# Token attention: values as the stationary operand, four units in a batch, the result transposed back

## The chip, the cores and the metric

One core of a Trainium2 chip runs the whole program. The metric is device time of one execution in microseconds (us), lower is better. Engines are named as the profile names them: PE (TensorE matmul), PEld (its weight loads), DVE (VectorE), ACT (ScalarE), POOL (GpSimd), SP (the DMA queue's engine).

## What is computed

The reference is a chain of four blocks on a batch of 4. The change touches the first block only, which runs together with the second in one loop.

```
# block 1 (tokens): ecg, pcg = x[..., 0], x[..., 1]; 512 tokens, 64 channels, keys of 8
qkv_ecg_intra = attn(ecg w1, ecg w2, ecg w3)   # softmax(q k^T / sqrt(8)) v
qkv_ecg_inter = attn(ecg w4, pcg w5, pcg w6)
ecg_out = qkv_ecg_inter + alpha * qkv_ecg_intra
qkv_pcg_intra = attn(pcg w7, pcg w8, pcg w9)
qkv_pcg_inter = attn(pcg w10, ecg w11, ecg w12)
pcg_out = qkv_pcg_inter + gamma * qkv_pcg_intra
h = concat(ecg_out, pcg_out)                   # 512 x 128 per image
# block 2 (text): 4 transformer layers on 77 tokens, 128 wide, 8 heads
# block 3: linear attention over the 589 rows, block 4: attention, gate, 8 experts
```

## The kernel before

The first loop has four turns. Turn `t` does the token attention of image `t` and text layer `t` for all four texts. Token attention is cut into 16 units: unit `n` is one tile of 128 queries (`i = n // 4`) with one of four heads (`a = n % 4`; 0 and 1 are the intra and inter head of the ecg half, 2 and 3 of the pcg half). In iteration `n` of 0 to 17, each engine's `first_loop_turn` issues, in an order written out by hand:

- PE: scores of unit `n` (`tok_scores`, L632, into bank `n % 2`), pieces of the text layer at fixed iterations (the `AT_...` lists), the transposes of unit `n-1`'s probabilities (`tok_turn`, L602 with `prob`), and the values of unit `n-2` (`tok_values`, L651).
- DVE: the row maximum of unit `n` (`tok_max`, L1123), a drain, the reciprocal of unit `n-1`'s sum (`tok_rsum`, L1127), text pieces, and the scaled output of unit `n-2` (`tok_out`, L1135 for the intra head, L1138 for the inter head, which adds the two).
- ACT: the exponential of unit `n` (`tok_exp`, L1616), text pieces, and the copy of unit `n-1`'s transposed probabilities out of PSUM (`tok_probT`, L1621).

In `tok_values` the stationary side is a 128x128 piece of `probT`, the moving side the 128 value columns of both heads of a pair, of which 64 are used. Four matmuls accumulate over the four key tiles; a matmul in fp32 stands in the trace as two instructions, so a unit has eight.

```
pe.wait_ge(S["probT_ready"], nth(b, UNITS, n + 1))
pe.wait_ge(S["out_done"], nth(b, UNITS, n + 1))
for j in range(TT):
    mm = pe.matmul(ps[:, BANK_O, 0:2 * CH], probT[:, n % 2, j * P:(j + 1) * P], v_tok[:, j, ...], ...)
```

Text pieces that the prediction names: `normalise` (L1153), its transposes, the scaling into `hT` (L1163), the key, query and value projections (L666, L668, L671), `tv` (L1178), the text transposes L602 with `ts` and their copies `tpT` (L1630), the output projection (L720), the up projection (L727), the down projection (L734), and `txt_residual` with `norm_stats` (L1203, L1143, L1146), which starts the next layer. Iterations 4 to 9 hold the text attention, 11 the output projection, 15 to 17 the text MLP.

At a turn's end PE runs the up projection, the next image's query and key projection (L613), the values of unit 15 and the down projection; the next turn opens with the value projection (L620, waits for `out_done`, since it uses bank 3 too). After the loop PE waits for `seq_tok`, transposes weights, ACT copies them (L1686) and then normalises the image rows for block 3 (L1695), for which it needs POOL's `deviations`, released by `stat_tok`.

Of the kernel before, what the change touches and what calls it, by code (L numbers as in the profile page):

```python
# [21 lines left out]
P = 128  # L22
# [39 lines left out]
def fusion_kernel(nc, A, out):  # L62
    ctx = ExitStack()
    with ctx:
# [98 lines left out]
        probT = sb1("probT", [P, 2, TOK])  # L163
# [3 lines left out]
        intra = sb1("intra", [P, 2, CH])  # L167
# [115 lines left out]
        for n in ("""const_pool x_loaded qk_weights qk_repeated qk_high params txt_ids txt_embed params_later setup_psum setup_done  # L283
                  proj_full xT_ready q_ready k_ready va_ready vb_ready
                  score_full max_ready prob_ready probT_full probT_ready out_full out_done
# [21 lines left out]
        AT_SPLIT = 14  # L307
        HALF = HEADS * TXT // 2
# [5 lines left out]
        BANKS_UP = [5, 6, 7, 4]  # L314

# [134 lines left out]
        def _(pool):  # L450
# [73 lines left out]
            with pool.Fori(0, LAYERS) as l:  # L524
                pool.wait_ge(S["tx_norm"], nth(l, 2, 1))
                add_bias(pool, bo_r, l)
                rstd_txt(l, 2)
                pool.wait_ge(S["tx_norm"], nth(l, 2, 2))
                add_bias(pool, b2_r, l)

                pool.wait_ge(S["e_high"], nth(l, 1, 1))
                experts = bass.ds(2 * l, 2)
                pool.tensor_tensor(w1_l[:, experts, :], w1_raw[:, :, :], w1_h[:, experts, :].bitcast(F32), ALU.subtract).then_inc(S["e_split"], 1)

                pool.wait_ge(S["stat_tok"], nth(l, 1, 1))
                tiles = bass.ds(l * TILES, TT)
                deviations(tiles, TT)
                rstd_txt(l, 3)
# [61 lines left out]
        def _(pe):  # L600
# [14 lines left out]
            def tok_project_v(b):  # L615
                pe.wait_ge(S["out_done"], nth(b, UNITS, 1))
                for half in range(2):
                    for t in range(2):
                        tile_ = 2 * half + t
                        mm = pe.matmul(ps[:, BANK_V + half, t * 256:(t + 1) * 256], xT[:, tile_ * P:(tile_ + 1) * P],  # L620
                                       w_tv[:, :], start=True, stop=True)
                    mm.then_inc(S["proj_full"], 1)

            def tok_scores(b, n):
                i, a = divmod(n, 4)
# [19 lines left out]
            def tok_values(b, n):  # L645

                a = n % 4
                pe.wait_ge(S["probT_ready"], nth(b, UNITS, n + 1))
                pe.wait_ge(S["out_done"], nth(b, UNITS, n + 1))
                for j in range(TT):  # L650
                    mm = pe.matmul(ps[:, BANK_O, 0:2 * CH], probT[:, n % 2, j * P:(j + 1) * P],  # L651
                                   v_tok[:, j, a // 2 * 2 * CH:(a // 2 + 1) * 2 * CH], start=(j == 0), stop=(j == TT - 1))
                mm.then_inc(S["out_full"], 1)
# [84 lines left out]
            def first_loop_turn(t, last=False):  # L738

                tok_project_v(t)  # L740
                for n in range(UNITS + 2):
# [24 lines left out]
                    if n >= 2:  # L766
                        tok_values(t, n - 2)
# [4 lines left out]
                    if n == AT_DOWN:  # L772
                        txt_down(t)

# [326 lines left out]
        def _(dve):  # L1101
# [8 lines left out]
            dve.sem_inc(S["out_done"], 1)  # L1110
            dve.sem_inc(S["lin_free"], 2)
# [13 lines left out]
            def tok_rsum(b, n):  # L1125
                dve.wait_ge(S["prob_ready"], nth(b, UNITS, n + 1))
                dve.reciprocal(rsum[:, n:n + 1], psum_e[:, n:n + 1])  # L1127

            def tok_out(b, n):
                i, a = divmod(n, 4)  # L1130
                s = a // 2
                dve.wait_ge(S["out_full"], nth(b, UNITS, n + 1))
                o = ps[:, BANK_O, a % 2 * CH:(a % 2 + 1) * CH]
                if a % 2 == 0:
                    dve.tensor_scalar(intra[:, s, :], o, rsum[:, n:n + 1], mix[:, s:s + 1], ALU.mult, ALU.mult).then_inc(S["out_done"], 1)  # L1135
                else:
                    dst = seq[:, bass.ds(b * TILES + i, 1), s * CH:(s + 1) * CH]
                    dve.scalar_tensor_tensor(dst, o.unsqueeze(1), rsum[:, n:n + 1], intra[:, s, :].unsqueeze(1), ALU.mult, ALU.add).then_inc(S["out_done"], 1)  # L1138
# [71 lines left out]
            def first_loop_turn(t, last=False):  # L1210
                for n in range(UNITS + 2):
                    if n < UNITS:
                        tok_max(t, n)
                    if n == AT_NORM1:
                        normalise(t, 1)
                    dve.drain()
                    if 1 <= n <= UNITS:
                        tok_rsum(t, n - 1)
# [24 lines left out]
                    if n >= 2:  # L1243
                        tok_out(t, n - 2)
                    if AT_NORM2 <= n < AT_NORM2 + 2:
                        normalise_part(t, 2, n - AT_NORM2)
                    if n >= 8 and n % TT == 0:
                        seq_stats(t, n // TT - 2)
                dve.drain().then_inc(S["seq_tok"], 1)
                seq_stats(t, TT - 1)  # L1250
# [5 lines left out]
                txt_residual(t, "tx_f2", 2)  # L1256
                norm_stats(t, 3)
# [24 lines left out]
            norm_stats(0, 1)  # L1282
            with dve.Fori(0, BATCH - 1) as t:
                first_loop_turn(t)
# [325 lines left out]
        def _(act):  # L1610
# [8 lines left out]
            def tok_probT(b, n):  # L1619
                act.wait_ge(S["probT_full"], nth(b, UNITS, n + 1))  # L1620
                act.activation(probT[:, n % 2, :], ps[:, BANK_T, :], ACT.Copy).then_inc(S["probT_ready"], 1)  # L1621
# [26 lines left out]
            def first_loop_turn(t, last=False):  # L1648
# [196 lines left out]
```

## Time and profile before

| | us |
|---|---|
| runs shown (3) | 762.92, 767.12, 767.73; median 767.12 |
| the profiled execution | 764.5 |
| its span, first to last instruction | 762.7 |

The first loop stands at about 22 to 265 us of the span. The trace gives each instruction's start and duration; the text below calls a row by its start time. In the timeline view `xN` merges N instructions that stand next to each other; in brackets is the idle time before, and who ended it.

### The profile page before, as it was taken

Reading aid. Unit: us, or ns where it says so; the run is one execution under the profiler, and the core shown is the slowest. Engines: PE = TensorE matmul, PEld = TensorE weight load, DVE = VectorE, ACT = ScalarE, POOL = GpSimd, SP = SyncE. Lnnn points to the kernel's source line nnn. Section 1 sums busy time; section 2 is a strip of 40 time slices with the busy share of each in tenths; the row PEclk is TensorE's granted clock in tenths of the full one; section 3 lists DMA queues with packets and bytes.
Section 4 is the critical chain, followed back from the end, with each engine's and each line's share of the span. In section 5 each row is a group of like instructions: output and inputs, shape, how many; then the busy total and the mean of one; then the engine's idle time right before and its main releaser. Section 6 shows DMA issues by size and latency. Waiting matters only on the chain.

```text
span 762.7 us, 13617 instructions
## 1 busy us (share of the span) xinstructions
PE 683.0 (90%) x4371; PEld 533.2 (70%) x4371; DVE 504.0 (66%) x1175; ACT 414.2 (54%) x867; POOL 110.8 (15%) x151
## 2 busy tenths in 40 slices
PE   2999999899899968988996697689999999999997
PEld 1677778778778735764784385448788888888896
DVE  3666576576576575547546565666477777778786
ACT  1455555655555463144114256235487777778775
POOL 5102201300300311112106501520100000000000
PEclk9999999999999988999898699679899999999999
DMA  3200200200150000000000000000052111111110
GB/s 78 78 2 5 76 3 3 69 10 3 54 162 2 1 0 1 2 1 0 0 0 9 1 1 2 0 0 0 0 127 72 55 50 56 46 59 40 33 32 10
DMA packets 25586, 21.83 MB, mean 29 GB/s; under 512 B 3766, under 2 KB 19516, under 8 KB 25551
## 3 DMA queue, kind: packets, MB, share of 16 engines
q1 hardware_dynamic: 25423, 21.23, 9.8%
q8 instruction: 19, 0.31, 0.2%
q0 software_dynamic: 128, 0.16, 0.1%
q14 instruction: 16, 0.13, 0.1%
HBM read 19.94 MB, written 1.28 MB: 28 GB/s over the span
## 4 chain that ended last, share of the span: by engine, by line
PE 73%; DVE 9%; issue 6%; ACT 4%; DVEq 3%; POOL 2%; POOLq 1%; SPq 1%; ACTq 0%; DMA 0%
PE ps L1063 14%; PE ps L1072 13%; PE ps L602 7%; PE ps L651 5%; PE ps L966 4%; PE ps L995 4%; PE ps L840 3%; PE ps L705 3%; PE ps L857 2%; POOL ssr L585 2%; PE ps L835 2%; PE ps L734 2%; PE ps L682 2%; PE ps L823 2%; PE ps L880 1%
## 5 line engine op out<-in xcount | busy, mean ns | idle before, releaser
L1818 ACT ACTIVATE hid<-ps,vcol_f 128x512 f32<-128x512 f32 (+1 forms) x160 | 107.2, 675 | 43.0 <-PE ps L1063 42.9
L1564 DVE TENSOR_TENSOR hid_l<-hid,hid_h 128x512 fp32r<-128x512 f32 (+1 forms) x160 | 103.3, 648 | 35.5 <-ACT hid_h L1820 32.1
L1820 ACT ACTIVATE hid_h<-ps,vcol_f 128x512 fp32r<-128x512 f32 (+1 forms) x120 | 80.6, 672 | 0.0
L1616 ACT ACTIVATE prob<-ps,nmax 128x512 f32<-128x512 f32 x64 | 44.0, 688 | 54.2 <-DVE nmax L1123 51.9
L651 PE MATMUL ps<-v_tok,probT 128*128 128x128 f32 x512 | 71.3, 285 | 0.6 <-DVE seq L1138 0.4
L651 PEld LDWEIGHTS ps<-v_tok,probT 128*128 128x128 f32 x512 | 65.9, 200 | 3.0 <-issue 2.9
L1063 PE MATMUL ps<-y_h,w_h 128*128 (+2 forms) x160 | 61.3, 383 | 0.0
L1063 PE MATMUL ps<-y_l,w_h 128*128 (+2 forms) x160 | 60.9, 381 | 0.0
L1063 PE MATMUL ps<-y_h,w_l 128*128 (+2 forms) x160 | 60.8, 380 | 0.0
L1072 PE MATMUL ps<-hid_h,w_l 128*128 128x512 f32 (+1 forms) x160 | 59.7, 373 | 0.0
L1072 PE MATMUL ps<-hid_l,w_h 128*128 128x512 f32 (+1 forms) x160 | 59.6, 372 | 0.0
L1072 PE MATMUL ps<-hid_h,w_h 128*128 128x512 f32 (+1 forms) x160 | 59.5, 372 | 0.0
L602 PE MATMUL ps<-ident,prob 128*128 128x128 f32 x256 | 41.7, 288 | 11.8 <-ACT prob L1616 7.4
L1123 DVE TENSOR_REDUCE nmax<-ps 128x1 f32<-128x512 f32 x64 | 43.9, 686 | 11.9 <-PE ps L632 10.5
L1743 ACT ACTIVATE lo<-ps 128x512 f32<-128x512 f32 (+1 forms) x20 | 11.3, 564 | 72.5 <-PE ps L840 72.5
L1755 ACT ACTIVATE fp<-ps,fnm 128x512 f32<-128x512 f32 (+4 forms) x40 | 22.9, 573 | 38.6 <-DVE fnm L1449 38.2
L602 PEld LDWEIGHTS ps<-ident,prob 128*128 128x128 f32 x256 | 29.6, 148 | 17.9 <-ACT prob L1616 14.9
L1621 ACT ACTIVATE probT<-ps 128x512 f32<-128x512 f32 x64 | 38.0, 594 | 7.0 <-PE ps L602 6.6
L966 PE MATMUL ps<-fk,fq 128*128 128x512 f32 (+5 forms) x96 | 36.8, 485 | 4.0 <-DVE fq L1497 4.0
L1449 DVE TENSOR_REDUCE fnm<-ps 128x1 f32<-128x512 f32 (+4 forms) x40 | 21.9, 546 | 24.1 <-PE ps L969 23.9
L995 PE MATMUL ps<-fpT,qkv 128*128 128x128 f32 (+2 forms) x240 | 34.9, 282 | 1.9 <-ACT foT L1778 1.7
L1063 PEld LDWEIGHTS ps<-y_h,w_h 128*128 128x128 f32 x160 | 30.7, 192 | 6.5 <-ACT hid_h L1820 1.2
(269 smaller groups left out, 1438.8 us busy)
## 6 DMA issues: line engine op xcount, KB each, us to landing
gate_b<-gimg_d SPq DMA_DIRECT2D x32, 256.0 KB, 3.2
w<-in_L_txt_W SPq DMA_DIRECT2D x8, 256.0 KB, 2.8
w_raw<-in_L_ffn_W SPq DMA_DIRECT2D x8, 256.0 KB, 3.6
w_e<-in_L_ffn_W SPq DMA_DIRECT2D x8, 256.0 KB, 4.7
gate_b<-gtxt_d SPq DMA_DIRECT2D x8, 154.0 KB, 3.0
x_in<-in_x SPq DMA_DIRECT2D x4, 256.0 KB, 3.9
out<-seq SPq DMA_DIRECT2D x4, 256.0 KB
w_k<-in_L_txt_Wk SPq DMA_DIRECT2D x4, 64.0 KB, 1.8
```

The source lines that it names most:

```text
L602: return pe.transpose(dst, src, ident[0:rows_in, 0:rows_in])
L651: mm = pe.matmul(ps[:, BANK_O, 0:2 * CH], probT[:, n % 2, j * P:(j + 1) * P], v_tok[:, j, a // 2 * 2 * CH:(a // 2 + 1) * 2 * CH], start=(j ...
L966: pe.matmul(ps[0:r, 4 * s + c // 512, 0:w], lhsT, fk[:, s, c:c + w], start=True, stop=False, skip_group_check=True)
L995: mm = pe.matmul(ps[:, 4 * s + 3, h * P:h * P + r], qkv[0:c, s, j, 2 * D:3 * D], fpT[0:c, s, j * r:(j + 1) * r], start=(j == 0), stop=(j = ...
L1063: mm = pe.matmul(ps[:, n % 4, 0:width], w[:, e, f * P:(f + 1) * P], y[:, cols], start=(k == 0), stop=(k == 2))
L1072: mm = pe.matmul(ps[:, 4 + (e + 1) % 2, 0:width], w[:, e * EK + f, :], h[:, e % 2, f, 0:width], start=(f == 0 and k == 0), stop=(f == EK - ...
L1123: dve.tensor_reduce(nmax[:, n:n + 1], ps[:, n % 2, :], AX.X, ALU.max, negate=True).then_inc(S["max_ready"], 1)
L1564: dve.tensor_tensor(hid_l[:, e % 2, f, 0:width], hid[:, n % 4, 0:width], hid_h[:, e % 2, f, 0:width].bitcast(F32), ALU.subtract).then_inc( ...
L1616: act.activation(prob[:, n % 2, :], ps[:, n % 2, :], ACT.Exp, bias=nmax[:, n:n + 1], accum_out=psum_e[:, n:n + 1]).then_inc(S["prob_ready" ...
L1621: act.activation(probT[:, n % 2, :], ps[:, BANK_T, :], ACT.Copy).then_inc(S["probT_ready"], 1)
L1818: op = act.activation(hid[:, n % 4, 0:width], ps[:, n % 4, 0:width], ACT.Gelu_apprx_tanh, bias=bias)
L1820: op = act.activation(hid_h[:, e % 2, f, 0:width], ps[:, n % 4, 0:width], ACT.Gelu_apprx_tanh, bias=bias)
```

## The change

The values become the stationary operand (128x64) and the transposed probabilities of two query tiles the moving one (128x256). Four units form a batch: two heads (`h`) by two query tiles (`i`). Head `h` writes output rows `64h` to `64h+63` of bank 3. The result is channels by queries, so ACT copies it to `oT`, PE transposes it back in two 128x128 pieces, and DVE scales and adds. Values are issued at iterations 5, 6, 9, 10, 13, 14 (two key tiles each) and 17 (all four); the copies and back transposes at 7, 11, 15 and at the turn's end. `tok_rsum` and the drain of each iteration go. The maxima of units 0 and 1 are issued at the end of the turn before; `txt_residual` and `norm_stats` of the turn's end move ahead of `seq_tok`, the image statistics behind the two maxima.

```diff
+        BATCHES = UNITS // 4
+        AT_BATCH_VALUES = [[5, 5, 6, 6], [9, 9, 10, 10], [13, 13, 14, 14], [17, 17, 17, 17]]
+        AT_BATCH_BACK = [7, 11, 15]
+        AT_BATCH_OUT = [8, 12, 16]
+        def unit(n):
+            batch, m = divmod(n, 4)
+            return 2 * (batch // 2) + m % 2, 2 * (batch % 2) + m // 2
...
+            def tok_batch_values(b, k, j):
+                if j == 0:
+                    pe.wait_ge(S["probT_ready"], nth(b, UNITS, 4 * k + 4))
+                    pe.wait_ge(S["out_done"], nth(b, BATCHES, k + 1))
+                for h in range(2):
+                    a = 2 * (k // 2) + h
+                    mm = pe.matmul(ps[h * CH:(h + 1) * CH, BANK_O, 0:2 * P], v_tok[:, j, a * CH:(a + 1) * CH], probT[:, k % 2, h, j, :],
+                                   start=(j == 0), stop=(j == TT - 1))
+                if j == TT - 1:
+                    mm.then_inc(S["batch_done"], 1)
+            def tok_turn_back(b, k):
+                pe.wait_ge(S["oT_ready"], nth(b, BATCHES, k + 1))
+                for i in range(2):
+                    mm = transpose(ps[:, BANK_O, (2 + i) * P:(3 + i) * P], oT[:, i * P:(i + 1) * P], P)
                 mm.then_inc(S["out_full"], 1)
...
+            def tok_out(b, k):
+                s, i0, units_ = k // 2, 2 * (k % 2), slice(4 * k, 4 * k + 4)
+                dve.wait_ge(S["prob_ready"], nth(b, UNITS, 4 * k + 4))
+                dve.reciprocal(rsum[:, units_], psum_e[:, units_])
+                dve.drain()
+                intra = rsum[:, units_].rearrange("p (i a) -> p i a", a=2)[:, :, 0]
+                dve.tensor_scalar(intra, intra, mix[:, s:s + 1], None, ALU.mult)
+                dve.drain()
+                dve.wait_ge(S["out_full"], nth(b, BATCHES, k + 1))
+                dve.tensor_tensor(parts[:, :, :, :], ps[:, BANK_O, 2 * P:4 * P]..., rsum[:, units_]..., ALU.mult).then_inc(S["out_done"], 1)
+                dve.drain()
+                dve.tensor_tensor(seq[:, bass.ds(b * TILES + i0, 2), s * CH:(s + 1) * CH], parts[:, :, 0, :], parts[:, :, 1, :], ALU.add)
...
+            def tok_oT(b, k):
+                act.wait_ge(S["batch_done"], nth(b, BATCHES, k + 3))
+                act.activation(oT[:, :], ps[:, BANK_O, 0:2 * P], ACT.Copy).then_inc(S["oT_ready"], 1)
```

On ACT `tok_oT` stands behind `tok_exp` of the same iteration and ahead of `tok_probT`. On POOL `rstd_txt(l, 3)` moves ahead of the wait for `stat_tok`.

PE from iteration 10 to the scores of iteration 12, before (`ident,prob` is the transposing of probabilities, `v_tok,probT` the values, `w_o,cT` the text output projection):

```order
L632 MATMUL ps<-kT,qT 128x512
L602 MATMUL ps<-ident,tctx 128x77 x4
L635 REGISTER_ALU
L602 MATMUL ps<-ident,prob 128x128 x4
L651 MATMUL ps<-v_tok,probT 128x128 x4
L632 MATMUL ps<-kT,qT 128x512
L720 MATMUL ps<-w_o,cT 77x128 x4
L635 REGISTER_ALU
L602 MATMUL ps<-ident,prob 128x128 x4
L651 MATMUL ps<-v_tok,probT 128x128 x4
L632 MATMUL ps<-kT,qT 128x512
```

And after:

```order
L643 MATMUL ps<-kT,qT 128x512
L612 MATMUL ps<-ident,tctx 128x77 x4
L646 REGISTER_ALU
L612 MATMUL ps<-ident,prob 128x128 x4
L662 MATMUL ps<-probT,v_tok 64x256 x4
L643 MATMUL ps<-kT,qT 128x512
L738 MATMUL ps<-w_o,cT 77x128 x4
L646 REGISTER_ALU
L612 MATMUL ps<-ident,prob 128x128 x4
L612 MATMUL ps<-ident,oT 128x128 x2
L643 MATMUL ps<-kT,qT 128x512
```

Iteration 10 holds half a batch in the place of one unit's values; iteration 11 holds the two back transposes in that place.

PE at the turn's end, before, from the transposes of the next image (`x_in`) over the up projection (`hT,w`) and the next query and key projection (`xT,w_qk`) to the down projection (`w,gact`) and the loop's branch:

```order
L602 MATMUL ps<-ident,x_in 128x128 x4
L602 MATMUL ps<-ident,prob 128x128 x4
L651 MATMUL ps<-v_tok,probT 128x128 x4
L727 MATMUL ps<-hT,w 128x308 x4
L611 REGISTER_ALU
L613 MATMUL ps<-xT,w_qk 128x512 x2
L651 MATMUL ps<-v_tok,probT 128x128 x4
L734 MATMUL ps<-w,gact 77x128 x16
```

And after:

```order
L612 MATMUL ps<-ident,x_in 128x128 x4
L612 MATMUL ps<-ident,prob 128x128 x4
L745 MATMUL ps<-hT,w 128x308 x4
L621 REGISTER_ALU
L623 MATMUL ps<-xT,w_qk 128x512 x2
L662 MATMUL ps<-probT,v_tok 64x256 x8
L752 MATMUL ps<-w,gact 77x128 x16
L612 MATMUL ps<-ident,oT 128x128 x2
```

One unit's values leave the place ahead of the up projection; a whole batch stands ahead of the down projection, and its back transposes behind it.

DVE over the branch into the next turn, before, from the last unit's output to the normalising of the next text layer (`mv` and `st` are the image statistics, `tx_st` and `tx_mv` the text's):

```order
L1138 SCALAR_TENSOR_TENSOR seq<-ps,rsum,intra 128x64
L1208 BN_STATS st<-seq 128x6
L1253 BN_AGGR mv<-st 128x2 x4
L1255 ISA
L1255 COPY mv_l<-mv 128x8
L1203 TENSOR_TENSOR tx<-ps,tx_res 77x512
L1143 BN_STATS tx_st<-tx 77x6 x4
L1146 BN_AGGR tx_mv<-tx_st 77x2 x4
L1283 REGISTER_ALU
L1283 COMPARE_AND_BRANCH
L1123 TENSOR_REDUCE nmax<-ps 128x1 x2
L1153 TENSOR_SCALAR tx_n<-tx,tx_mv,tx_rs 77x128 x4
```

And after, to the loop's branch, behind which the normalising stands:

```order
L1158 TENSOR_TENSOR parts<-ps,rsum 128x256
L1162 ISA
L1162 TENSOR_TENSOR seq<-parts 128x2x64
L1227 TENSOR_TENSOR tx<-ps,tx_res 77x512
L1167 BN_STATS tx_st<-tx 77x6 x4
L1170 BN_AGGR tx_mv<-tx_st 77x2 x4
L1146 ISA
L1147 TENSOR_REDUCE nmax<-ps 128x1
L1146 REGISTER_ALU
L1147 TENSOR_REDUCE nmax<-ps 128x1
L1232 BN_STATS st<-seq 128x6
L1232 ISA
```

The last output now stands directly ahead of the text residual, and the image statistics between the two maxima and the normalising.

## Rows read from the trace of the kernel before

**Rows 1.** The page, part 1: busy time of each engine.

```profile
PE 683.0 (90%) x4371; PEld 533.2 (70%) x4371; DVE 504.0 (66%) x1175; ACT 414.2 (54%) x867; POOL 110.8 (15%) x151
```

**Rows 2.** Lines by form, first loop (20 to 268 us): busy us, mean ns | idle before.

```profile
L651 PE MATMUL ps<-v_tok,probT 128*128 128x128 f32 x512 | 71.3, 285 | 0.6 <-DVE seq L1138 0.4
...
L1135 DVE TENSOR_SCALAR intra<-ps,rsum,mix 128x64 f32<-128x64 f32 x32 | 10.9, 341 | 21.5 <-PE ps L651 21.5
L1127 DVE RECIPROCAL rsum<-psum_e 128x1 f32<-128x1 f32 x64 | 10.5, 164 | 6.4 <-issue 0.9
```

**Rows 3.** Timeline, turn 1, iteration 8: start us, us, engine, line.

```profile
115.65 0.42 ACT L1630 ACTIVATE tpT<-ps 77x308 f32<-77x308 f32 x1 [0.19 <-PE ps L602]
...
115.89 1.06 PE L651 MATMUL ps<-v_tok,probT 128*128 128x128 f32 x8
116.09 0.60 ACT L1621 ACTIVATE probT<-ps 128x512 f32<-128x512 f32 x1
...
116.78 0.44 PE L602 MATMUL ps<-ident,ts 77*77 77x77 f32 x4
...
117.26 0.42 ACT L1630 ACTIVATE tpT<-ps 77x308 f32<-77x308 f32 x1 [0.57 <-PE ps L602]
```

**Rows 4.** Timeline, turn 1, iterations 13 to 15.

```profile
128.59 0.67 DVE L1123 TENSOR_REDUCE nmax<-ps 128x1 f32<-128x512 f32 x1
...
129.97 0.59 ACT L1621 ACTIVATE probT<-ps 128x512 f32<-128x512 f32 x1
...
130.70 0.63 PE L602 MATMUL ps<-ident,prob 128*128 128x128 f32 x4 [0.41 <-ACT probT L1621]
...
131.17 1.06 PE L651 MATMUL ps<-v_tok,probT 128*128 128x128 f32 x8
...
132.15 0.49 PE L632 MATMUL ps<-kT,qT 24*128 24x512 f32 x1
```

**Rows 5.** Timeline, from turn 1's end into turn 2.

```profile
135.09 0.63 PE L602 MATMUL ps<-ident,prob 128*128 128x128 f32 x4 [0.26 <-ACT probT L1621]
...
136.44 2.24 PE L727 MATMUL ps<-hT,w 128*128 128x308 f32 x8
...
142.91 0.38 DVE L1253 BATCH_NORM_AGGREGATE mv<-st 128x2 f32<-128x6 f32 x4
...
144.62 1.89 PE L620 MATMUL ps<-w_tv,xT 128*128 128x256 f32 x8
144.82 0.69 DVE L1203 TENSOR_TENSOR tx<-ps,tx_res 77x512 f32<-77x512 f32 x1 [1.18 <-PE ps L734]
...
147.10 0.69 DVE L1123 TENSOR_REDUCE nmax<-ps 128x1 f32<-128x512 f32 x1 [0.20 <-PE ps L632]
...
148.56 1.10 DVE L1153 TENSOR_SCALAR tx_n<-tx,tx_mv,tx_rs 77x128 f32<-77x128 f32 x4
...
148.66 0.66 PE L602 MATMUL ps<-ident,prob 128*128 128x128 f32 x4 [1.72 <-ACT prob L1616]
...
150.94 1.91 PE L651 MATMUL ps<-v_tok,probT 128*128 128x128 f32 x8
...
155.96 0.29 DVE L1178 TENSOR_TENSOR tv<-ps,bv_r 77x128 f32<-77x128 f32 x1 [0.47 <-PE ps L671]
```

**Rows 6.** Windows of 1 us behind that: busy us of engines, PEclk, DMA.

```profile
151.00:152.00 1.00, 1.00 (x6) 1.00 (x6) 0.45 (x1) 0.85 (x3) 0.13 (x1) 0.50 0.00 0
```

**Rows 7.** Timeline, PE, block 3.

```profile
307.07 1.16 PE L835 MATMUL ps<-lq,lsbd 128*128 128x128 f32 x8
308.16 1.09 PE L840 MATMUL ps<-la,lv 128*64 128x128 f32 x16
309.19 0.42 PE L849 MATMUL ps<-lv,lktok 128*32 128x128 f32 x8
```

**Rows 8.** Timeline, turn 0, iteration 2.

```profile
28.33 1.92 PE L651 MATMUL ps<-v_tok,probT 128*128 128x128 f32 x8
```

**Rows 9.** Timeline, the loop's exit.

```profile
270.34 3.19 ACT L1695 ACTIVATE xn<-seq,nb_l,rs_l 128x128 f32 x8
```

More of the change, by code:

```diff
@@ L166, in fusion_kernel @@
         rsum = sb1("rsum", [P, UNITS])
-        intra = sb1("intra", [P, 2, CH])
+        parts = sb1("parts", [P, 2, 2, CH])
         tx = sb1("tx", [TXT, BATCH, D])
@@ L615, in tok_project_v @@
             def tok_project_v(b):
-                pe.wait_ge(S["out_done"], nth(b, UNITS, 1))
                 for half in range(2):
+                    if half == 1:
+                        pe.wait_ge(S["out_done"], nth(b, BATCHES, 1))
                     for t in range(2):
@@ L624, in tok_scores @@
             def tok_scores(b, n):
-                i, a = divmod(n, 4)
+                a, i = unit(n)
                 if n == 0:
@@ L765, in first_loop_turn @@
                         tok_project_qk(t + 1)
-                    if n >= 2:
-                        tok_values(t, n - 2)
+                    for k in range(BATCHES):
+                        for j in range(TT):
+                            if n == AT_BATCH_VALUES[k][j]:
+                                tok_batch_values(t, k, j)
+                    if n in AT_BATCH_BACK:
+                        tok_turn_back(t, AT_BATCH_BACK.index(n))
                     if n in AT_TURN:
@@ L1242, in first_loop_turn @@
                         tok_queries_keys(t + 1)
-                    if n >= 2:
-                        tok_out(t, n - 2)
+                    if n in AT_BATCH_OUT:
+                        tok_out(t, AT_BATCH_OUT.index(n))
                     if AT_NORM2 <= n < AT_NORM2 + 2:
                         normalise_part(t, 2, n - AT_NORM2)
-                    if n >= 8 and n % TT == 0:
-                        seq_stats(t, n // TT - 2)
-                dve.drain().then_inc(S["seq_tok"], 1)
-                seq_stats(t, TT - 1)
+                    if n == UNITS + 1:
+                        dve.drain()
+                        for i in range(2):
+                            seq_stats(t, i)
+                tok_out(t, BATCHES - 1)
+                txt_residual(t, "tx_f2", 2)
+                norm_stats(t, 3)
+                dve.drain().then_inc(S["seq_tok"], 1)
+                if not last:
+                    for n in range(2):
+                        tok_max(t + 1, n)
+                for i in range(2, TT):
+                    seq_stats(t, i)
                 dve.drain()
@@ L1282, in _ @@
             norm_stats(0, 1)
+            for n in range(2):
+                tok_max(0, n)
             with dve.Fori(0, BATCH - 1) as t:
```

49 lines of the change are left out of this document (19 added, 30 removed).

## The prediction, made before the changed kernel ran

> **What bounds the kernel now.** I read the page first, then the lines of the first loop, then its timeline one iteration at a time, and the windows last. The page shows PE busy for 683.0 us, 90% of the span [rows 1]; the change touches only the first loop, where the values are PE's costliest line with 71.3 us of records, and where DVE stands idle for 21.5 us ahead of the intra head's output, waiting for those values [rows 2]. The records overlap: eight of them stand as 1.06 us from 115.89, but the next PE instruction starts at 116.78, so a unit's values hold PE for 0.89 us [rows 3]. 64 units make 57 us. The reader is to see that this is not 57 us of the path.
>
> The loop has three kinds of stretches. In the text attention (iterations 4 to 8) PE works almost without a gap, and the step that ends last is a ring: values, text transposes, ACT's copy `tpT`, the text values [rows 3]. In iterations 11 to 15 PE waits 0.41 us in a unit: the transposes at 130.70 wait for ACT's copy of the unit before, which stands on ACT behind the exponential, which waits for DVE's maximum at 128.59 [rows 4]. So there DVE, then ACT, then PE form the chain, and PE's own work is not its bound. At the turn's end PE runs a packed series until the down projection, and then a serial DVE chain rules: residual at 144.82, statistics, first maximum at 147.10, normalising at 148.56 [rows 5]. PE waits 1.72 us of it (148.66), and the clock granted behind that is 0.50, the 1.2 GHz level [rows 6]; the values of unit 0 fall into it and take 1.91 us in the place of 1.06 [rows 5].
>
> **The price of the new values.** The block of line 840 is the same form: stationary 128x64, outputs alternating between row halves. Its 16 instructions of 128 columns start at 308.16 and the next line starts at 309.19: 1.03 us, where 16 of the old form would take 1.78 (twice 0.89) [rows 3, 7]. So the two halves run beside each other. Half a batch, 8 instructions of 256 columns, has the same number of columns, so I take 1.03 us and a batch at one go 1.95. There is an entry fee: line 835's eight instructions, of the old form, take 1.09 us to line 840's start, not 0.89 [rows 7]. Half a batch between other forms so costs 1.2. Without the overlap it would be the price of line 620, 1.89 us for 8 instructions of 256 columns [rows 5], and it cannot be below half of that, 0.95, the ends of that range. The Trainium skill ("TensorEngine Tiling (Array Packing)", Tiling Modes) says that changing the tiling mode drains the engine; rows 7 agree, with about 0.2 us on entry. That rule speaks against cutting a batch in two: by it 7 stretches a turn pay, 4 × 7 × 0.2 = 5.6 us, and without it the sum below would be lower by that at most.
>
> **The sum, part by part, per turn, against the profiled execution (764.5 us; its span is 762.7 and 1.8 lies around it).**
>
> Iterations 2 to 4 lose their values. In turn 0 the first take 1.92 us [rows 8], stand ahead of the projections and run at 1.2 GHz; some 0.5 us of the projections then fall into the slow clock in their place: −1.4, once (for the later turns it is in the turn's end below). In iterations 3 and 4 DVE is late (`tv`, then the keys, then the text maximum); a reciprocal and an output go from its queue, 0.164 and up to 0.34 us of records [rows 2], which partly overlap their neighbours: −0.3 a turn.
>
> Iterations 5 and 6 get half a batch for one unit's values: 1.2 − 0.89 = +0.3 each. Iterations 7 and 8 lose 0.89, but ACT takes the text copy at 115.65, the probabilities' copy at 116.09 (0.60), and only then the second text copy, now at 117.26 [rows 3]: it can move up to 116.7, so −0.5 each. Together −0.4 a turn.
>
> Iterations 9 to 14: half a batch in four of them, 1.03 to 1.2 for 0.89, on PE; none in 11 and 12, though 11 has the back transposes, which wait for `oT` behind the exponential on ACT. On DVE four reciprocals and four outputs (4 × 0.164 + 4 × 0.34 = 2.0 us at most [rows 2]) become one `tok_out`: a reciprocal and a small product of 0.16 each, one of 256 columns, between 0.34 (64 columns [rows 2]) and 0.69 (512 [rows 5]), say 0.45, one of 128, say 0.35, and four drains: 1.2. But the whole 1.2 stands in iteration 12, with half of `normalise`, ahead of the maximum of unit 13; now two waits and two outputs stand there. That maximum starts as late as before, and from it the chain of rows 4 runs unchanged: 0.67 of maximum, the exponential, the copy at 129.97, transposes at 130.70, values. I take +0.1 a turn. Ends: +1.2 (each of four half batches 0.3 longer on the path) and −1.6 (PE's 0.41 us of waiting gone from four units). The Trainium skill ("TensorEngine Tiling (Array Packing)", Performance Considerations) says that tiling speeds up TensorE but not the emptying of PSUM. By it the lower end is out of reach: rows 4 agree, where PE waits 0.41 us for ACT; by PE's own work alone it would be 4 × −1.6 = −6.4 us.
>
> Iterations 15 and 16: from the scores at 132.15 to the up projection at 136.44 pass 4.29 us [rows 4, 5]. Two values go (1.78). The new chain: scores to maximum 0.5, maximum and exponential 1.4 (128.59 to 129.97 [rows 4]), the `oT` copy 0.4 (like the 0.42 of `tpT` [rows 3]) and its signal 0.1, back transposes 0.25, two sets of transposes 0.47 each: 3.6. −0.7 a turn.
>
> Iteration 17: a whole batch for one unit, 1.95 − 0.89 = +1.05 a turn, on the path, since the down projection is queued behind it.
>
> The turn's end, three times. Behind the down projection now stand two back transposes and their signal (0.45), the product (0.45) and the addition with its drains (0.3) before the residual, less 0.2 that is waited today: the first maximum comes 0.95 later. Then the normalising stands behind two maxima and the image statistics: the aggregation is 0.38 [rows 5], with two statistics and a copy an estimate of 1.3, so it comes 2.9 us behind the first maximum, not 1.46: +1.45. Against that, unit 0's values (1.91 at the slow clock) no longer stand between the normalising and the projections: −2.0. Together +0.4 each.
>
> The loop's exit, once. `seq_tok` moves behind residual and statistics, so PE's weight transposes begin some 3.4 us behind the down projection and not at once; ACT's copies of them (L1686) and the normalising of the image rows follow one by one, at 270.34 today [rows 9], and block 3 begins with them. `stat_tok` comes late as well, but less. +3.5. Lower end +1.5, if only `stat_tok` holds it.
>
> Sum: −1.4 + 4 × (−0.3 − 0.4 + 0.1 − 0.7 + 1.05) + 3 × 0.4 + 3.5 = −1.4 − 1.0 + 1.2 + 3.5 = +2.3 us. Against 764.5 that is 766.8; the median of the runs shown lies 2.6 above the profiled execution, and with it the sum gives 769.4. I say 768. A change of 1%, 7.6 us, is about what a measurement can tell from none.
>
> **Rivals.**
>
> *Slower: the slow clock lasts longer.* Today PE pauses 1.72 us at the turn's start [rows 5] and gets one stretch at 1.2 GHz. In the new order it first waits for the first maximum as long again and then, with no values to run, for the normalising: two pauses. If the slow stretch doubles, the projections (about 2 us of PE at full clock) take 2 us more at three ends and at the exit: +8 on 766.8, 775. For it: rows 6 come behind one pause of that kind. Against: between the pauses PE has transposes and scores. It decides from the place where PE waits for the normalising for over a microsecond.
>
> *Slower: the halves don't overlap at 256 columns.* 1.7 us more a batch (line 620's price for 16 instructions, not half of it), on the path in some 14 of 16 batches: +24, 791. Against it is line 840, alike in all but the width.
>
> *Faster: the DVE wait was the bound.* The 21.5 us that DVE idles for values [rows 2] stand ahead of later maxima. If `tok_out` costs 0.8 and not 1.2, the maximum of unit 13 comes early, PE's 0.41 us waits go in four units a turn and the half batches are met without the entry fee: 4 × (−1.6 − 7 × 0.2) = −12, so 755. Against it: the text pieces on DVE stay in the same iterations.
>
> **How the numbers follow.** No change within 1%: 0.60 (its own range 761 to 775). The clock rival 0.20, no overlap 0.04; slower by over 1%: 0.24. Faster by over 1%: 0.16. The range 755 to 779 takes in the faster rival's value and the clock rival's with its spread, and leaves the missing overlap out.
>
> **What would show it.** Right: line 662's 256-column instructions in about 1.0 us per eight; DVE's wait for values gone; the maximum of unit 13 no earlier against its scores of iteration 11; the up projection earlier and the down projection later; the normalising about 2.9 us behind the first maximum; the image rows' normalising 3 us later behind the down projection. Wrong: iterations 11 to 15 shorter by over 1 us a turn, the exit unmoved, or a second slow stretch at a turn's start.

## The result, and the profile after

The changed kernel takes 804.7 us (median of 4 runs, 802.0 to 805.4) against 767.4; the ratio is 1.047, with a 95% interval of 1.041 to 1.053. Forecast were 768 and a range of 755 to 779: it is slower, and by far more than the range allowed. A ratio, here and below, leaves out runs over 1.5% above the shortest of the same kernel. The profiled execution has a span of 803.1 us, 40.4 more than before.

First the busy time of each engine and the granted clock over 40 slices of the span, from the page of the kernel after:

```profile
PE 711.0 (89%) x4147; PEld 520.2 (65%) x4147; DVE 490.3 (61%) x1111; ACT 418.9 (52%) x883; POOL 110.3 (14%) x151
...
PEclk9885887779588796999989769869989999999999
```

Against [rows 1] DVE is 14 us less busy, and TensorE has 224 instructions fewer, yet 28 us *more* busy time. The new matmuls are wider, but the main cause is in the last row: in 12 of the first 15 slices, the first loop, the granted clock is below 9 tenths. The same as one window over the first loop, of before and then of after (span of the window; busy us and instructions of PE, PEld, DVE, ACT, POOL; granted clock; DMA share; GB/s):

```profile
24.00:266.00 242.00, 226.59 (x1649) 185.07 (x1650) 159.19 (x438) 135.72 (x286) 34.38 (x42) 0.98 0.11 32
```

```profile
24.00:300.00 276.00, 251.18 (x1422) 170.25 (x1422) 144.00 (x364) 140.82 (x302) 33.09 (x38) 0.79 0.10 28
```

The clock has two levels, 1.00 (2.4 GHz) and 0.50 (1.2 GHz). A mean of 0.79 over 276 us is 276 × 0.21 / 0.5 = 116 us at the low one; before it was 242 × 0.02 / 0.5 = 10 us, about 3.4 behind each of the starts of turns 1 to 3. The loop is 34 us longer.

Where does it fall? Windows of 4 us in turn 1 of the kernel after:

```profile
116.00:120.00 4.00, 3.91 (x38) 2.81 (x36) 2.28 (x3) 2.40 (x5) 0.00 (x0) 1.00 0.00 0
120.00:124.00 4.00, 3.91 (x33) 2.91 (x33) 2.71 (x5) 2.75 (x7) 0.00 (x0) 1.00 0.00 0
124.00:128.00 4.00, 3.93 (x34) 3.17 (x33) 2.28 (x8) 2.75 (x7) 0.00 (x0) 0.74 0.00 0
128.00:132.00 4.00, 4.00 (x21) 2.54 (x20) 0.49 (x2) 0.91 (x3) 0.00 (x0) 0.50 0.00 0
132.00:136.00 4.00, 4.00 (x18) 2.10 (x18) 0.69 (x1) 1.58 (x4) 0.00 (x0) 0.50 0.00 0
```

Read the first number behind the comma: TensorE is shown busy for 3.91 of 4 us before the clock falls. No pause of TensorE stands ahead of this fall. What it did then is in the timeline (start us, us, engine, line, operation):

```profile
116.42 0.60 PE L612 MATMUL ps<-ident,prob 128*128 128x128 f32 x4
116.96 1.08 PE L662 MATMUL ps<-probT,v_tok 128*64 128x256 f32 x8
117.97 0.50 PE L612 MATMUL ps<-ident,ts 77*77 77x77 f32 x4
...
121.74 0.60 PE L612 MATMUL ps<-ident,prob 128*128 128x128 f32 x4
122.18 0.38 PE L612 MATMUL ps<-ident,oT 128*128 128x128 f32 x2
...
123.43 1.28 PE L723 MATMUL ps<-tv,tpT 77*77 77x17 f32 x16
...
126.70 2.26 PE L723 MATMUL ps<-tv,tpT 77*77 77x17 f32 x16
128.81 1.09 PE L612 MATMUL ps<-ident,prob 128*128 128x128 f32 x4
129.83 1.98 PE L662 MATMUL ps<-probT,v_tok 128*64 128x256 f32 x8
```

Between the half batch at 116.96 and that at 129.83 lie iterations 7 and 8 of the turn, which have no token values any more: transposes, scores, and the text attention with values of 17 columns. Behind them, from some 126 us on, all that TensorE does costs almost double: transposes 1.09 for 0.60, text values 2.26 for 1.28, half a batch 1.98 for 1.08. The price of the new values at full clock, by the way, is the one forecast: 1.08 us of records, and 117.97 − 116.96 = 1.01 from start to next start.

The first maximum of each turn adds it up (kernel after; the row's first number is its start):

```profile
23.52 1.29 DVE L1147 TENSOR_REDUCE nmax<-ps 128x1 f32<-128x512 f32 x2 [3.32 <-PE ps L643]
94.08 1.29 DVE L1147 TENSOR_REDUCE nmax<-ps 128x1 f32<-128x512 f32 x2 [0.23 <-issue]
165.46 1.29 DVE L1147 TENSOR_REDUCE nmax<-ps 128x1 f32<-128x512 f32 x2 [0.23 <-issue]
237.72 1.29 DVE L1147 TENSOR_REDUCE nmax<-ps 128x1 f32<-128x512 f32 x2 [0.23 <-issue]
...
289.33 0.69 DVE L1147 TENSOR_REDUCE nmax<-ps 128x1 f32<-128x512 f32 x1 [1.03 <-PE ps L643]
```

The same starts in the trace of before are 23.59, 85.92, 147.10, 208.16 and, for the last maximum, 255.72. So:

| stretch | before | after | more |
|---|---|---|---|
| to the first maximum | 23.6 | 23.5 | −0.1 |
| turns 0, 1, 2 | 62.3, 61.2, 61.1 | 70.6, 71.4, 72.3 | 8.2, 10.2, 11.2 |
| turn 3, to its last maximum | 47.6 | 51.6 | 4.1 |
| from there to the end | 507.0 | 513.8 | 6.8 |

The sum is 40.4, the difference of the spans. All but 6.8 us lies in the loop, and most of it where the clock is low.

### The profile page after: what moved, and what is told of

Its sections match the earlier page's. It is cut to its first block, busy times and chain, and to the rows that moved or that the text cites. A ratio compares the mean times of both kernels' runs of the same rounds, so it can differ in the third digit from the quotient of the medians.

```text
span 803.1 us, 13067 instructions
## 1 busy us (share of the span) xinstructions
PE 711.0 (89%) x4147; PEld 520.2 (65%) x4147; DVE 490.3 (61%) x1111; ACT 418.9 (52%) x883; POOL 110.3 (14%) x151
## 3 DMA queue, kind: packets, MB, share of 16 engines
HBM read 19.94 MB, written 1.28 MB: 26 GB/s over the span
## 4 chain that ended last, share of the span: by engine, by line
PE 75%; DVE 8%; issue 6%; ACT 3%; DVEq 3%; POOL 2%; POOLq 1%; SPq 1%; ACTq 0%; DMA 0%
PE ps L1086 13%; PE ps L1095 12%; PE ps L612 9%; PE ps L662 5%; PE ps L989 4%; PE ps L1018 4%; PE ps L723 3%; PE ps L863 3%; PE ps L880 2%; POOL ssr L595 2%; PE ps L858 2%; PE ps L643 2%; PE ps L903 2%; PE ps L752 2%; PE ps L700 2%
## 5 line engine op out<-in xcount | busy, mean ns | idle before, releaser
L612 PE MATMUL ps<-ident,prob 128*128 128x128 f32 x256 | 52.9, 344 | 15.1 <-ACT prob L1646 9.3
L1095 PE MATMUL ps<-hid_l,w_h 128*128 128x512 f32 (+1 forms) x160 | 59.6, 372 | 0.0
L612 PEld LDWEIGHTS ps<-ident,prob 128*128 128x128 f32 x256 | 38.5, 181 | 21.3 <-ACT prob L1646 17.8
L662 PE MATMUL ps<-probT,v_tok 128*64 128x256 f32 x256 | 45.1, 491 | 0.0
L643 PE MATMUL ps<-kT,qT 24*128 24x512 f32 x64 | 37.5, 621 | 0.0
L1479 DVE TENSOR_REDUCE fnm<-ps 128x1 f32<-128x512 f32 (+4 forms) x40 | 21.8, 546 | 23.9 <-PE ps L992 23.6
```

The source lines that it names most:

```text
L612: return pe.transpose(dst, src, ident[0:rows_in, 0:rows_in])
L643: pe.matmul(ps[:, BANK_S + n % 2, :], qT[rows_, i * P:(i + 1) * P], kT[rows_, :], start=True, stop=True).then_inc(S["score_full"], 1)
L662: mm = pe.matmul(ps[h * CH:(h + 1) * CH, BANK_O, 0:2 * P], v_tok[:, j, a * CH:(a + 1) * CH], probT[:, k % 2, h, j, :], start=(j == 0), sto ...
L1095: mm = pe.matmul(ps[:, 4 + (e + 1) % 2, 0:width], w[:, e * EK + f, :], h[:, e % 2, f, 0:width], start=(f == 0 and k == 0), stop=(f == EK - ...
```

## The experiments

Two readings are possible. Theory A: the clock fell because the values' work had gone from the middle of the turn, and TensorE, now the bound, lost the time by it. Theory B: the new order and its waits lost the time, and the clock is a side effect. In the edits `fill` stands for the matmuls added. The kernel before was run again beside each set of runs, with medians of 763.2 to 768.4 us; each ratio goes by the runs beside it, so kernels of different sets are better compared by their ratios.

**Half the columns in the old kernel.** The kernel before, with the values of one head in place of two; results as before.

```diff
-  mm = pe.matmul(ps[:, BANK_O, 0:2 * CH], probT[:, n % 2, j * P:(j + 1) * P],
-                 v_tok[:, j, a // 2 * 2 * CH:(a // 2 + 1) * 2 * CH], start=(j == 0), stop=(j == TT - 1))
+  mm = pe.matmul(ps[:, BANK_O, a % 2 * CH:(a % 2 + 1) * CH], probT[:, n % 2, j * P:(j + 1) * P],
+                 v_tok[:, j, a * CH:(a + 1) * CH], start=(j == 0), stop=(j == TT - 1))
```

> The kernel before, its order and waits untouched; each unit's values move only the wanted head's 64 columns of v_tok and not the 128 of both heads, so no instruction is added and each of these four is as long or shorter. Theory A (the granted clock follows how much work TensorE really has in the middle of a turn, and the loss of 37 us in the changed kernel is the loss of that clock): stretches at 0.50 appear inside the turns, and the time rises, by 5 to 35 us. Theory B (the loss is that of the new order and its waits, and the clock only falls because PE pauses in them): nothing of the order changes, the clock stays near 1.00 in the turns, 767 us or up to 6 us less.

Measured: 817.4 us, median of 4 (802.0 to 825.8); the ratio of the two shorter runs, 802.0 and 810.3, is 1.051 (1.041 to 1.060), some 39 us and above the 5 to 35 that theory A gave. Their mean granted clock over the whole run is 0.89 and 0.87, that of the kernel before 0.94 to 0.95. The profiled run is the longest, so only its turn 0 is read here, up to the first fall. A unit's values in it and three windows, then the same of the kernel before:

```profile
47.78 1.00 PE L651 MATMUL ps<-v_tok,probT 128*128 128x64 f32 x8
...
48.00:52.00 4.00, 3.92 (x35) 3.01 (x34) 2.46 (x7) 2.39 (x5) 0.00 (x0) 1.00 0.01 2
52.00:56.00 4.00, 3.92 (x41) 3.52 (x40) 2.77 (x6) 2.78 (x6) 0.00 (x0) 0.96 0.01 4
56.00:60.00 4.00, 4.00 (x21) 3.62 (x20) 1.00 (x4) 1.49 (x4) 0.00 (x0) 0.50 0.00 0
```

```profile
50.95 1.06 PE L651 MATMUL ps<-v_tok,probT 128*128 128x128 f32 x8
...
48.00:52.00 4.00, 4.00 (x40) 3.49 (x40) 2.54 (x6) 2.10 (x5) 0.00 (x0) 1.00 0.00 2
52.00:56.00 4.00, 3.91 (x43) 3.44 (x40) 1.96 (x7) 2.83 (x6) 0.00 (x0) 1.00 0.02 4
56.00:60.00 4.00, 3.92 (x37) 3.23 (x37) 2.31 (x8) 1.80 (x4) 0.00 (x0) 1.00 0.00 0
```

The two kernels issue the same instructions in the same order. From iteration 5 on, up to the fall, they also run at the same pace: eight value instructions take 1.00 us with 64 columns and 1.06 with 128, and the maxima of units 5 to 8 come 3.8, 5.1 and 5.0 us apart in both. TensorE is shown busy for 3.92 and 3.91 of 4 us. The one difference is the width of one line, and with half of it the clock falls where it did not fall before. This is theory A by itself, with no new order and no new wait, and B falls as the account of the main loss: less work, the same order, some 39 us more.

**Work added to the new kernel.** Four matmuls without use in iterations 7, 8, 11, 12, 15 and 16:

```diff
+ def fill(bank):
+     for j in range(TT):
+         pe.matmul(ps[:, bank, 0:P], v_tok[:, j, 0:P], v_tok[:, j, P:2 * P], start=True, stop=True)
-  def tok_turn_back(b, k):
+  def tok_turn_back(b, k, filled=False):
      pe.wait_ge(S["oT_ready"], nth(b, BATCHES, k + 1))
+     if filled:
+         fill(BANK_O)
...
+ if n == 8:
+     pe.wait_ge(S["tx_shift"], nth(t, BATCH, BATCH))
+     fill(5)
+ if n in (12, 16):
+     fill(7)
```

> The kernel after with work added: four matmuls of 128 x 128 by 128 columns of fp32, whose result nobody reads, in iterations 7, 8, 11, 12, 15 and 16 of each turn, those without values of a batch. They add some 0.9 us each time at full clock, 6 x 4 x 0.9 = 21 us of PE in all. Theory A (work taken out of the turn's middle lets the clock fall): the clock in the middle of the turns is back at 1.00, and the time falls to 770 to 790 in spite of the work. Theory B (order and waits): the work comes on top, 805 to 826 us, and the low stretches stay.

Measured: 790.7 us (786.8 to 792.0), ratio 1.029 (1.022 to 1.035): 14 us faster than the changed kernel, with 24 pieces of work more, and 0.7 us above the 770 to 790 of theory A. The first loop:

```profile
24.00:286.00 262.00, 236.71 (x1602) 170.04 (x1603) 144.89 (x364) 140.05 (x302) 33.11 (x38) 0.94 0.10 29
```

In the middle of all turns the clock is back at 1.00; 0.50 is left behind the turns' starts and at the exit. A holds.

**Transposes as the work added.** The same places, another kind:

```diff
-     for j in range(TT):
-         pe.matmul(ps[:, bank, 0:P], v_tok[:, j, 0:P], v_tok[:, j, P:2 * P], start=True, stop=True)
+     for j in range(5):
+         transpose(ps[:, bank, 0:P], v_tok[:, j % TT, 0:P], P)
```

> The kernel after with filler in the same six iterations, but made of transposes: five of 128 x 128 fp32, results not read, about as long on TensorE as the four matmuls they replace. If what counts is that TensorE is busy, or what the records show as busy, the middle of the turns is back at 1.00 as with matmuls, and the time is the same 787 to 793 us. If transposes don't count as work for the clock, 0.50 stays in the middle of the turns and the added time comes on top: 805 to 830 us.

Measured: 781.1 us (780.0 to 782.5), ratio 1.022 (1.016 to 1.029). I had mis-sized them: five transposes take 0.54 us from start to next start, not 0.9. But the clock they hold as well. The stretch of turn 1 in which the kernel after fell to 0.50:

```profile
116.00:120.00 4.00, 3.91 (x40) 3.31 (x38) 2.38 (x8) 3.03 (x7) 0.00 (x0) 1.00 0.00 0
120.00:124.00 4.00, 3.91 (x37) 2.78 (x37) 1.83 (x5) 1.60 (x4) 0.00 (x0) 1.00 0.00 0
124.00:128.00 4.00, 3.60 (x28) 2.41 (x26) 1.98 (x5) 3.04 (x8) 0.00 (x0) 1.00 0.01 3
128.00:132.00 4.00, 3.38 (x23) 2.33 (x23) 3.40 (x15) 1.35 (x4) 1.21 (x2) 1.00 0.05 13
```

The Trainium skill ("TensorE: Matmul & The Clock Gate", Part 4: PE-mode transpose) says that the fast clock does not engage for transposes and that they don't count as busy in the same way. Here, among other work, transposes kept it at 1.00.

This run also prices the new order by itself. Between the maxima of iterations 7 and 8 the kernel after needs 123.38 − 118.93 = 4.45 us at full clock, this one 116.84 − 111.93 = 4.91: this filling costs 0.46 on the path. If all 24 do, the span of 778.3 would be 778.3 − 24 × 0.46 = 767.3 without them, 4.6 over before. They do not all cost the same: the next one costs nothing (3.38 us to the following maximum in turn 3 of both), those of iterations 11 and 12 0.3 together (9.90 and 9.60 us from the maximum of iteration 11 to the last in turn 3), and the two behind the last maximum 1.15. That is 1.9 a turn, and 770.7, 8.0 over before. Both are estimates, and both leave to the order what is still at 0.50 in this run: 6.8 us behind each of the starts of turns 1 to 3, where before has 3.4. So of the 40 us some 5 to 8 are the order's and some 32 to 35 the clock's.

**The same work, spread.** The kernel after, its pieces at other iterations:

```diff
- AT_BATCH_VALUES = [[5, 5, 6, 6], [9, 9, 10, 10], [13, 13, 14, 14], [17, 17, 17, 17]]
- AT_BATCH_BACK = [7, 11, 15]
+ AT_BATCH_VALUES = [[5, 6, 7, 7], [9, 10, 11, 11], [13, 14, 15, 15], [17, 17, 17, 17]]
+ AT_BATCH_BACK = [8, 12, 16]
```

> The kernel after with the same instructions at other places: the four pieces of a batch's values in iterations 5, 6, 7, 7 and not 5, 5, 6, 6 (9, 10, 11, 11 and 13, 14, 15, 15 likewise; the last batch stays at 17), the transposes back one iteration later. No work is added or taken away. If the clock falls because the work is bunched, so that iterations 7, 8, 11 and 12 have none, the stretches at 0.50 in the middle of the turns get shorter or go, and the time falls to 770 to 795 us. If it falls because the turn as a whole has less work for TensorE, they stay, and the time is 800 to 812 us.

Measured: 806.6 us (801.0 to 808.8), ratio 1.052 (1.045 to 1.059), as the kernel after. The loop:

```profile
24.00:304.00 280.00, 251.21 (x1411) 167.64 (x1412) 145.11 (x364) 141.27 (x302) 34.75 (x38) 0.79 0.09 27
```

0.79 again, and in turn 1 the clock is at 0.50 from 129 to 140 and from 146 to 153 us, as in the kernel after in the middle of the turn. Moving the work by one iteration does not bring the clock back; adding work does.

**Full rows in place of row halves.** Each matmul of the values takes both heads' channels; half of each result is not used.

```diff
-  mm = pe.matmul(ps[h * CH:(h + 1) * CH, BANK_O, 0:2 * P], v_tok[:, j, a * CH:(a + 1) * CH], probT[:, k % 2, h, j, :],
+  mm = pe.matmul(ps[:, BANK_O, 2 * h * P:2 * (h + 1) * P], v_tok[:, j, (a - h) * CH:(a - h + 2) * CH], probT[:, k % 2, h, j, :],
...
-  act.activation(oT[:, :], ps[:, BANK_O, 0:2 * P], ACT.Copy).then_inc(S["oT_ready"], 1)
+  for h in range(2):
+      op = act.activation(oT[h * CH:(h + 1) * CH, :], ps[h * CH:(h + 1) * CH, BANK_O, 2 * h * P:2 * (h + 1) * P], ACT.Copy)
```

> The kernel after, its order and waits untouched; each matmul of the values takes both heads' 128 channels as the stationary side, so its result fills all rows, and the two heads no longer run beside each other in row halves; one of the two row halves of each result is not used. PE's own price of a batch rises from 2.2 us to some 3.4 to 3.9, 16 x 1.2 to 1.7 = 19 to 27 us in all. Theory A: more work in the iterations of the values, none in those without: the clock still falls in the latter, perhaps for less long, 795 to 825. Theory C (the switch into and out of row halves is what costs, by draining the array and by the clock): the low stretches go, and the time falls to 770 to 790.

Measured: 815.7 us (811.1 to 818.9), ratio 1.064 (1.057 to 1.071). Half a batch now takes 1.73 us from start to next start (108.92 to 110.65) and not 1.01, and ACT's copy, in two pieces, 0.75 and not 0.38. The clock in the loop is 0.88, better than 0.79, but in turn 1 it still falls at some 125 us, behind the iterations without values; the longer values and copies cost more than the clock brings. Theory C falls: without row halves the low stretches stay.

**Where the filled kernel still loses.** Two tries: filler at the turn's start as well, and then the old order at the boundary.

```diff
+ if n == 1:
+     for j in range(8):
+         pe.matmul(ps[:, 7, 0:P], ident[:, :], ident[:, :], start=True, stop=True)
+ if n in (2, 3, 4):
+     fill(BANK_O)
```

> The kernel after with the filler of the run before it (six iterations of each turn) and more at the turn's start: eight matmuls of 128 x 128 by 128 columns at iteration 1 and four at each of iterations 2, 3 and 4, results not read. There the run with the first filler still shows 0.50 for some 14, 10 and 7 us behind each start, where the kernel before has 3 to 4. Theory A (clock): these stretches go, 10 to 18 us come back, less what of the 5 us of work a turn lies on the path: 772 to 785 us. Theory B (the rest is the order's): the stretches go or stay, and the time stays at 790 or rises to 805.

Measured: 791.2 us (785.8 to 791.7), ratio 1.033 (1.026 to 1.040): nothing gained. In the profiled run one of the three stretches at 0.50 is gone (turn 1, 92 to 106 us before); turns 0 to 2 together are 2.3 us shorter and turn 3, up to its last maximum, is 1.9 longer. That the added work on the path took the rest is argued, not shown.

In the second, on DVE (POOL's `rstd_txt` goes back behind its `deviations` as well):

```diff
  tok_out(t, BATCHES - 1)
- txt_residual(t, "tx_f2", 2)
- norm_stats(t, 3)
  dve.drain().then_inc(S["seq_tok"], 1)
- if not last:
-     for n in range(2):
-         tok_max(t + 1, n)
...
  dve.tensor_copy(mv_l[:, bass.ds(t * TILES, TT), :], mv5[:, 0:TT, :]).then_inc(S["stat_tok"], 1)
+ txt_residual(t, "tx_f2", 2)
+ norm_stats(t, 3)
+ if not last:
+     for n in range(2):
+         tok_max(t + 1, n)
```

> The kernel with both fillers, and DVE's order at the end of a turn as it was before the change: image rows released and their statistics first, residual and text statistics and the next turn's maxima behind them; POOL's two steps back in their old order as well. My prediction gave the moved release 3.5 us at the loop's exit and the turn's ends some 0.4 us each for all of their edits: 2 to 4 us less than the run with both fillers. If the order at the boundary is not what costs, the same within 2 us.

Measured: 787.3 us (785.3 to 789.7), ratio 1.031 (1.024 to 1.038), 3.9 below, with intervals that overlap. Its trace shows both sides: from the last maximum to the end 510.1 us and not 515.1, but the first maximum of a turn comes 1.2 us later behind the last one of the turn before. The same edit on the kernel with transposes:

> The kernel after with the transposes as filler, and DVE's and POOL's order at the end of a turn as before the change. The run with matmuls as filler lost 4.9 us behind the last maximum by the new order (515.1 against 510.2 us in the traces). The same here: 781 less 4 to 5, 775 to 778 us. If that was chance, 781 again.

Measured: 781.8 us (780.9 to 782.7), against 781.1: nothing. Behind the last maximum 2.4 us are won (510.4 for 512.8), and the turns give them back: behind the starts of turns 1 to 3 the clock is at 0.50 for 10 to 14 us, where it was 6 to 7. So these runs cannot tell the boundary's old order from the new one.

**A filler in the old kernel.** The stretch at 0.50 behind each turn's start [rows 6] was there before the change; here eight matmuls stand in TensorE's wait of 1.72 us [rows 5].

```diff
+ if n == 1:
+     for j in range(8):
+         pe.matmul(ps[:, 7, 0:P], ident[:, :], ident[:, :], start=True, stop=True)
```

> The kernel before with eight matmuls added (128 x 128 by 128 columns, fp32, result not read) at iteration 1 of each turn, between the first scores and the first transposes, where PE waits 1.7 us and behind which the clock falls to 0.50 for some 2 us. If that wait is what lets the clock fall, the stretch at 0.50 behind it goes, and projections and normalising there run 1.5 to 2 us sooner, 3 to 4 times: 759 to 763 us. If the filler lies on the path instead, up to 4 us more: 771.

Measured: 756.7 us, median of 6 (756.3 to 760.2), ratio 0.987 (0.982 to 0.992), below the 759 to 763 expected. It beats both kernels. The loop:

```profile
24.00:260.00 236.00, 227.09 (x1714) 186.35 (x1712) 159.92 (x440) 135.29 (x287) 34.34 (x42) 1.00 0.11 33
```

The mean granted clock of this window is 1.00, and a turn takes 59.6 to 60.1 us and not 61.1 to 62.3, some 7 us over the loop. The same idea once more in the last block, fillers of 8, 4, 4, 8 and 6 between its transposes:

> The kernel before with the filler at iteration 1 of each turn, and more in the last block, where TensorE waits for the scaled rows and the clock falls to 0.50 for some 17 us in each of two passes: 8, 4, 4, 8 and 6 matmuls of 128 x 128 by 128 columns between the transposes there, results not read. Behind them stand three score pairs at 2.0 us and not 1.0 [estimate from the trace: 3 us a pass]. If the clock holds, 4 to 8 us less than with the first filler, 749 to 753; if the filler stands on the path, up to 6 us more, 763.

Measured: 755.4 us (752.5 to 757.7), ratio 0.987 (0.981 to 0.993), no better than the run before it within the intervals. The mechanism came, the size did not. The first and the fourth score pair there, of the kernel with one filler and then with two:

```profile
421.37 2.08 PE L972 MATMUL ps<-fk,fq 128*128 128x512 f32 x2 [2.01 <-DVE fq L1503]
...
427.21 1.02 PE L972 MATMUL ps<-fk,fq 128*128 128x512 f32 x2
```

```profile
423.94 1.12 PE L972 MATMUL ps<-fk,fq 128*128 128x512 f32 x2
...
428.18 1.02 PE L972 MATMUL ps<-fk,fq 128*128 128x512 f32 x2
```

The first takes 1.12 us and not 2.08, so the clock was there; but from the first to the fourth it is 4.24 us for 5.84, 1.6 a pass and not 3, since the third waits 0.63 us for ACT's exponential (426.72). Two passes are then 3 us, which this measurement cannot tell.

## Why the prediction was wrong

**The step that failed** is the clock in the middle of the turn: the sum takes every duration there at full clock [rows 3, 4] and has no term for a fall. Iterations 7 and 8 lose their values and are counted as a gain of 0.5 us each; 11 and 12 lose theirs at no price, since "PE's own work is not its bound". Against the clock rival the prediction says that "between the pauses PE has transposes and scores". TensorE had these and the text attention in iterations 7 and 8 of the kernel after, shown busy for 3.9 of 4 us, and the clock fell; the run with half the columns shows that the values' work is what had kept it up. At 1.2 GHz TensorE *is* the bound, also where DVE and ACT led before: it is busy for 4.00 of 4 us from 128 to 132 and from 132 to 136 us, and in iterations 14 and 15 DVE waits 1.05 and 2.38 us for the scores (maxima at 144.29 and 147.96), where before it waits for none (130.72 and 132.97). The loop is 34 us longer, and by the estimate above some 32 to 35 of the 40 us are the clock's. The busy share did not warn: the records show the same 3.9 of 4 us in the kernels whose clock then falls and in those whose clock stays.

**The rival that came nearest** had the right mechanism, "the slow clock lasts longer", and the wrong place and price. I put it at the turn's start, where TensorE pauses, at +8 us. That part did come: TensorE waits 2.56 us behind the first scores, the clock falls in that wait, and 0.50 stands from some 95 to 105.4 us. The wait for the normalising is 0.63 us, less than the microsecond from which the rival was to decide.

```profile
95.64 1.12 PE L612 MATMUL ps<-ident,prob 128*128 128x128 f32 x4 [2.56 <-ACT prob L1646]
...
96.93 1.13 DVE L1177 TENSOR_SCALAR tx_n<-tx,tx_mv,tx_rs 77x128 f32<-77x128 f32 x4 [0.36 <-issue]
...
98.11 0.78 PE L612 MATMUL ps<-ident,tx_n 77*128 77x77 f32 x4 [0.63 <-DVE tx_n L1177]
```

It lasts three times as long as before, and there are two more in the turn. That of 126 to 136 us begins without a pause. That of 143 to 153 stands behind two waits. In the second the text residual and its statistics (137.58 to 139.67) hold up the maximum on DVE, and with it ACT's exponential and copy:

```profile
138.39 0.44 PE L612 MATMUL ps<-ident,oT 128*128 128x128 f32 x2 [0.40 <-ACT oT L1660]
...
139.58 0.66 DVE L1147 TENSOR_REDUCE nmax<-ps 128x1 f32<-128x512 f32 x1
...
140.95 0.59 ACT L1655 ACTIVATE probT<-ps 128x512 f32<-128x512 f32 x1
...
141.68 0.63 PE L612 MATMUL ps<-ident,prob 128*128 128x128 f32 x4 [1.43 <-ACT probT L1655]
```

Before, the same transposes wait 0.34 us (128.34), with a unit's values of 1.13 us ahead of them; these are gone. How much of this stretch is these waits' and how much the missing work's was not told apart; the fillers, which stand around them, removed it too.

**The other terms, one by one.** Half a batch: 1.01 us to the next start, forecast 1.03; with full rows it is 1.73, so the halves overlap. The entry fee: the transposes ahead of it take 116.96 − 116.42 = 0.54 us to its start, and 122.18 − 121.74 = 0.44 where no row halves follow, so 0.10; the sum took 0.17 (1.2 − 1.03). The normalising: 96.93 − 94.08 = 2.85 us behind the first maximum, forecast 2.9. The loop's exit: the image rows' normalising begins 8.9 us behind the end of the down projection (296.26 + 3.72 = 299.98 to 308.90, below); before it was 262.21 + 3.72 = 265.93 to 270.34 [rows 9], 4.4. So +4.5, forecast +3.5. The up projection was to come 0.7 us earlier: in turn 3, whose end has the full clock again, it starts 292.21 − 289.33 = 2.88 us behind the last maximum; before it is 136.44 − 132.97 = 3.47 [rows 5], and 3.47 in turn 3 too. So 0.6 earlier. The kernel after:

```profile
292.21 2.24 PE L745 MATMUL ps<-hT,w 128*128 128x308 f32 x8
...
296.26 3.72 PE L752 MATMUL ps<-w,gact 128*77 128x128 f32 x32
...
308.90 3.19 ACT L1737 ACTIVATE xn<-seq,nb_l,rs_l 128x128 f32 x8
```

And before:

```profile
132.97 0.68 DVE L1123 TENSOR_REDUCE nmax<-ps 128x1 f32<-128x512 f32 x1
...
262.21 3.72 PE L734 MATMUL ps<-w,gact 128*77 128x128 f32 x32
```

From the last maximum of a turn to the first of the next the run with transposes takes 152.76 − 135.83 = 16.93 us and the kernel before 147.10 − 132.97 = 14.13. Less the 1.15 of its two fillings that is 1.65 more; the terms for this stretch (−0.7, +1.05 and +0.95) make 1.3. `tok_out` takes 1.46 us from its reciprocal to the end of its addition (125.24 to 126.70), forecast 1.2.

DVE's wait for the values is gone inside the turn, as forecast; in its place `tok_out` waits for the back transposes:

```profile
L1158 DVE TENSOR_TENSOR parts<-ps,rsum 128x256 f32<-128x256 f32 x16 | 6.8, 425 | 19.3 <-PE ps L612 18.7
```

Of these 18.7 us 16 stand at the ends of the turns (three times 3.0, and 6.8 at the exit), 0.7 in each iteration 16 and none in iterations 8 and 12. Yet iterations 9 to 15 get no shorter: from the maximum of iteration 9 to the last, the run with transposes takes 15.61 us in turn 1, some 0.3 of it its fillings, and the kernel before 15.29. So the rival that DVE's wait was the bound is not borne out; its condition, a `tok_out` of 0.8 us, did not come either.

One reading of the prediction is not shown: turn 0's first values, put at 1.2 GHz by their 1.92 us [rows 8], stand in a stretch whose granted clock is recorded as 1.00.

Together the sum of +2.3 us stands against an estimate of some 5 to 8 from the run with transposes, in which part is the longer slow stretch behind the starts. The order was priced about rightly, and the clock, which no term held, made the result.

## What to carry to other kernels

A saving on TensorE is not free of risk because TensorE is "busy anyway": ask what its granted clock rests on, and which stretch loses work to the change. Before such an edit, halve the work in the old order alone, or add useless work in the new one: each shows whether the clock is at stake. Where a wait of TensorE has a slow stretch behind it, a few matmuls without use may pay: here eight in each turn bring 1.3%. More of them, in the kernel after and in the last block, brought nothing that the runs could tell.

## What was not expected of the hardware

The granted clock fell to 0.50 with TensorE shown busy for 3.9 of 4 us and no pause in the records. The Trainium skill ("TensorE: Matmul & The Clock Gate", Part 1, HAM oscillation) tells of falls that come from idle gaps between bursts of matmuls; the stretch behind the turn's start stands behind such a gap, of 1.72 us [rows 5, 6], and goes when matmuls fill it. That of 126 to 136 us here, and the one that half the columns brought into turn 0 of the old order, stand behind none. Instructions with 64 and with 128 columns took nearly the same time (1.00 and 1.06 us for eight), and yet the clock held with 128 and fell with 64. Transposes without use held it at a lower price than matmuls without use, 0.54 us for five against 0.89 for four. Only one amount of each kind was run, so a cheaper filler may exist.
